# Attention and feed-forward on eight cores: two score tiles of the maximum pass move ahead of the reciprocals

## The chip, the cores and the metric

The kernel runs on the eight cores of one Trainium2 chip, one program on all of them, without any exchange between cores. Each core takes one of two batches and a quarter (256) of its 1024 tokens. The metric is the device time in microseconds (us) of the slowest core, from the first instruction of the program to the last and what lies around it.

## The reference, cut to what matters

```python
x = x + _L0_xattn_ref(_layernorm(x), ctx, ...)        # one head of 512, softmax over 2048 keys
x = x + _L0_ffn_ref(_layernorm(x), ...)               # LoRA experts, two of eight by the first token
# the part that the change touches: _L1_xattn_ref, 16 heads of 32, 2048 keys
q, k, v = split_heads(query @ Wq + bq), split_heads(key @ Wk + bk), split_heads(value @ Wv + bv)
logits = einsum('bhqd,bhkd->bhqk', q, k) * scale + mask * NEG
attn = softmax(logits, axis=-1)
out = merge_heads(einsum('bhqk,bhkd->bhqd', attn, v)) @ Wo + bo
x = x + out
x = x + _L1_ffn_ref(_layernorm(x), ...)               # 512 -> 128 -> 2048, gelu, -> 128 -> 512
```

## The kernel before

The program has three stages. The first computes the first attention, the experts, and the keys, values and queries of the second attention. The second, which the change touches, is the attention with 16 heads. The third is its output projection and the low-rank feed-forward network.

**The second stage** works in four quads of four heads (u = 0 to 3). Each quad needs two passes over its scores.

- The *first pass* finds each query's greatest score. TensorE computes a score tile of 128 queries by 512 keys into a bank of PSUM (line 1102), and VectorE reduces it to one maximum per query (`part_max`, line 1238). A quad has 4 heads x 2 query tiles x 4 key chunks = 32 such tiles. The tiles of quads 1 to 3 run in between the second pass of the quad before. They use three banks in turn, so a tile's matmul waits until VectorE has read the tile three places before it in the order (`first_read`). After the last tile of a quad VectorE computes the shift from the maxima (`shift_of`, lines 1182 to 1188), TensorE turns it (the "turn", line 1267), and VectorE moves it into the query tile (line 1193). The turn is one more member of the ring of three banks.
- The *second pass* has 16 steps per quad, one for each 128 keys. TensorE computes the scores of all four heads with the shift inside them (`second`, line 1296, four matmuls of 256 columns). ScalarE takes the exponential (line 1159, 1.03 us). TensorE multiplies with the values (`values`, line 1308, into PSUM bank `BOTH`). GpSimd adds the exponentials of two steps (`pair_sum`, line 1137), and TensorE sums that over the keys (`sum_pair`, line 1315).

Two steps are a **period**. There are 32 periods p, eight (`QP`) to a quad. TensorE's order in a period is fixed: `second(2p)`, place 0, `second(2p+1)`, place 1, `visit(p-1)` (the values of the two steps before and their pair's sum), place 2. The tiles of the first pass lie in places 0, 1 and 2. The tables `QUAD1_SLOTS` and `LATER_SLOTS` say how many lie in each: a key is the period counted from the start of the quad ahead (quad 2: period 8, quad 3: period 16), and the three numbers are the counts of the three places. Key -2 of quad 3 is thus period 14, and key 1 is period 17. `first_pass_order` deals the 32 tiles out in order, and puts the turn at the head of place 0 of the last period of the quad ahead (for quad 2's own turn period 15, for quad 1's period 7).

VectorE goes through the same order. In the period at key 1 (`INVERT_AT`) of quads 2 and 3 it also computes the four reciprocals of the sums of the quad that has just ended (line 1213, 64 columns each): one after each of the period's tiles, and any left over at the end of the period:

```python
            inverts = list(range(CHUNKS)) if p % QP == INVERT_AT and p >= QP else []
            for place in beside[p]:
                for x in place:
                    first(x)
                    if inverts:
                        invert(p // QP - 1, inverts.pop(0))
            for i in inverts:
                invert(p // QP - 1, i)
```

The first reciprocal waits until ScalarE has moved the quad's sums out of PSUM (`both_moved`, line 1151). GpSimd multiplies by them one period later (line 1143), and ScalarE adds the bias one period after that (line 1167).

The keys of a head are in one of ten slots. Heads 10 to 13 are loaded when quad 0's second pass has ended, and heads 14 and 15 when quad 1's has.

Of the kernel before, what the change touches and what calls it, by code (L numbers as in the profile page):

```python
# [284 lines left out]
def first_stage(nc, d, s, sh, m, sem):  # L285
# [528 lines left out]
    def tensor(pe):  # L814
# [65 lines left out]
        for step in ORDER:  # L880
# [104 lines left out]
            elif kind == "query1":  # L985
# [15 lines left out]
POOL_PAIRS = PERIODS - QP  # L1001
LED = 3
QUAD1_SLOTS = {p: (2, 2, 1) for p in range(6)}
LATER_SLOTS = {-2: (0, 1, 1), -1: (1, 1, 1), 0: (1, 1, 1), 1: (1, 2, 1), 2: (2, 2, 1), 3: (2, 2, 1), 4: (2, 2, 1),
               5: (2, 2, 1)}
TURN_PERIOD = QP - 1

# [1 line left out]
def first_pass_order():  # L1009
# [5 lines left out]
    for u in range(1, QUADS):  # L1015
        start = (u - 1) * QP
        tiles = [("tile", u, h, t, n) for h in range(HPQ) for t in range(QT) for n in range(NCH)]
        slots = QUAD1_SLOTS if u == 1 else LATER_SLOTS
        places = [(start + p, place) for p, counts in slots.items() for place, n in enumerate(counts) for _ in range(n)]
# [602 lines left out]
```

## Time and profile before

| | |
|---|---|
| time before, median of 3 runs | 343.18 us |
| the profiled execution's own time | 343.34 us |
| its span on the slowest core, from first to last instruction | 341.6 us |
| spans of the eight cores | 340.4 to 341.6 us |
| granted clock of TensorE, mean of each core | 0.998 to 1.000 |
| TensorE busy (matmuls), core 3 | 326.1 us, 95% |
| VectorE, ScalarE, GpSimd busy, core 3 | 222.7, 149.3, 116.8 us |

The profiled execution's time is 1.7 us above its span, and 0.16 us above the median. The rows are of core 3, whose span is the longest. The profile names the releaser of a wait by line. Line 1238 is VectorE's reading of a tile, and line 1102 is TensorE's tile.

### The profile page before, as it was taken

What the parts mean: (1) busy time and instruction counts of PE and PEld (TensorE: products, weight loads), DVE (VectorE), ACT (ScalarE), POOL (GpSimd) and SP (SyncE); (2) the same over time, 40 slices, a digit from 0 to 9 for tenths busy, and PEclk for the clock granted to TensorE, in tenths of its full rate; (3) what the DMA queues carried; (4) which work ended last, traced back from release to release, by engine and by line L of the source; (5) the groups of instructions that cost most, each with busy time, mean ns of one, the idle gap of its engine ahead of it and who ended that gap; (6) DMA issues with size and microseconds to landing.
All of it is one profiled execution on the core that took longest, in us unless ns stands there. A gap on an engine that the chain in (4) does not pass through costs nothing.

```text
span 341.6 us, 6286 instructions; the slowest of 8 cores (340.4 to 341.6 us)
## 1 busy us (share of the span) xinstructions
PE 326.1 (95%) x2373; PEld 256.1 (75%) x2373; DVE 222.7 (65%) x380; ACT 149.3 (44%) x234; POOL 116.8 (34%) x97
## 2 busy tenths in 40 slices
PE   2999999999998999999999999999999999999896
PEld 2888989898898988677888766666666666664795
DVE  5393843788739672634648898888887983885411
ACT  1383414404936361051321134465556565982463
POOL 6030300100792252570300007667657757200400
PEclk9999999999999999999999999999999999999999
DMA  7998998698999089850746118109506960000001
GB/s 166 305 310 295 123 229 260 158 170 206 132 279 244 31 175 223 196 113 0 160 103 146 50 54 187 38 15 231 128 2 149 319 183 0 2 2 0 4 16 48
DMA packets 24046, 46.56 MB, mean 136 GB/s; under 512 B 4778, under 2 KB 7850, under 8 KB 22332
## 3 DMA queue, kind: packets, MB, share of 16 engines
q1 hardware_dynamic: 23724, 46.14, 56.3%
q8 instruction: 20, 0.33, 0.5%
q14 instruction: 10, 0.08, 0.1%
q10 hardware_dynamic: 292, 0.01, 0.1%
HBM read 34.03 MB, written 8.93 MB: 126 GB/s over the span
## 4 chain that ended last, share of the span: by engine, by line
PE 76%; DMA 8%; DVE 7%; ACT 3%; issue 2%; POOL 2%; SPq 1%; DVEq 0%; ACTq 0%; POOLq 0%
PE ps L165 15%; PE ps L917 12%; PE ps L1102 9%; PE ps L1308 8%; PE ps L1296 8%; PE ps L877 7%; PE ps L951 5%; DMA scratch_k<-k_part 5%; PE ps L1315 3%; DMA w_k<-in_wk 3%; DVE part_max L1238 3%; PE ps L1509 2%; PE ps L1503 2%; PE ps L1473 2%; DVE inverse L1213 1%
## 5 line engine op out<-in xcount | busy, mean ns | idle before, releaser
L1159 ACT ACTIVATE exps<-ps 128x1024 f32<-128x1024 f32 x64 | 62.6, 1025 | 40.4 <-PE ps L1296 40.4
L1137 POOL TENSOR_TENSOR pair_sum<-exps,exps 128x1024 f32<-128x1024 f32 x24 | 57.2, 2384 | 65.4 <-ACT exps L1159 65.4
L1238 DVE TENSOR_REDUCE part_max<-ps 128x1 f32<-128x512 f32 x96 | 61.3, 681 | 12.6 <-PE ps L1102 12.2
L1102 PE MATMUL ps<-k_aug,q_aug 114*128 114x512 f32 x128 | 48.3, 430 | 1.8 <-DVE part_max L1238 0.9
L917 PE MATMUL ps<-w_kv,ctxT 128*128 128x512 f32 x192 | 48.5, 396 | 0.0
L165 PE MATMUL ps<-ctxT,w_kv 128*128 128x512 f32 x192 | 45.0, 392 | 0.0
L917 PEld LDWEIGHTS ps<-w_kv,ctxT 128*128 128x128 f32 x192 | 35.8, 188 | 8.5 <-issue 0.5
L1296 PEld LDWEIGHTS ps<-q_aug,k_aug 114*128 114x128 f32 x256 | 36.9, 188 | 6.8 <-issue 2.5
L165 PEld LDWEIGHTS ps<-ctxT,w_kv 128*128 128x128 f32 x192 | 35.6, 188 | 7.3
L1296 PE MATMUL ps<-q_aug,k_aug 114*128 114x256 f32 x256 | 40.2, 286 | 0.0
L1102 PEld LDWEIGHTS ps<-k_aug,q_aug 114*128 114x128 f32 x128 | 23.0, 188 | 16.1 <-DVE part_max L1238 12.0
L1308 PE MATMUL ps<-exps,v_sb 128*32 128x256 f32 x512 | 34.4, 385 | 0.0
L588 ACT ACTIVATE v_sb<-ps 128x512 f32<-128x512 f32 x16 | 9.6, 599 | 48.0 <-PE ps L917 48.0
L585 ACT ACTIVATE k_part<-ps,bk 128x512 fp32r<-128x512 f32 x16 | 10.9, 689 | 32.1 <-PE ps L165 19.2
L165 PE MATMUL ps<-folded,ctxT 128*128 128x258 f32 x192 | 23.9, 283 | 0.2 <-DVE k_part L737 0.2
L165 PEld LDWEIGHTS ps<-folded,ctxT 128*128 128x128 f32 x192 | 23.5, 189 | 0.7 <-DVE k_part L737 0.4
L737 DVE SCALAR_TENSOR_TENSOR k_part<-ps,bk,k_part 128x512 fp32r<-128x512 f32 x16 | 11.8, 740 | 18.7 <-ACT k_part L585 12.3
L785 DVE TENSOR_REDUCE early_max<-ps 128x1 f32<-128x1024 f32 x16 | 19.5, 1224 | 5.2 <-PE ps L1102 5.2
L1308 PEld LDWEIGHTS ps<-exps,v_sb 128*32 128x32 f32 x512 | 13.5, 109 | 12.4 <-issue 4.9
L951 PE MATMUL ps<-exps_high,ctx_high 128*128 128x258 f32 x64 | 18.3, 286 | 1.1 <-DVE ctx_low L758 1.1
L951 PE MATMUL ps<-exps_high,ctx_low 128*128 128x258 f32 x64 | 18.1, 282 | 0.0
L951 PE MATMUL ps<-exps_low,ctx_high 128*128 128x258 f32 x64 | 18.0, 282 | 0.0
(199 smaller groups left out, 491.5 us busy)
## 6 DMA issues: line engine op xcount, KB each, us to landing
k_aug<-scratch_k SPq DMA_DIRECT2D x48, 256.0 KB
scratch_k<-k_part SPq DMA_DIRECT2D x32, 256.0 KB, 8.7
stage<-in_ctxT SPq DMA_DIRECT2D x4, 1024.0 KB, 18.6
stage<-in_ctx SPq DMA_DIRECT2D x4, 1024.0 KB, 11.5
q_aug<-q_part SPq DMA_DIRECT2D x48, 32.0 KB, 1.9
k_aug<-rows SPq DMA_DIRECT2D x10, 128.0 KB
w_q_v<-in_wq0T SPq DMA_DIRECT2D x4, 256.0 KB, 6.7
w_k<-in_wk SPq DMA_DIRECT2D x1, 1024.0 KB, 11.3
```

The source lines that it names most:

```text
L165: last = nc.tensor.matmul(out, w, x, start=(k == 0), stop=(k == len(pairs) - 1))
L737: v.scalar_tensor_tensor(out=k_part[1][slot % K_SLOTS][:, :], in0=ps[:, bank(step), :], scalar=bk1[:, step[2]:step[2] + 1], in1=k_part[0][ ...
L785: v.tensor_reduce(m.early_max[:, i // 2, i % 2:i % 2 + 1], ps[:, at:at + 2, :].rearrange("p n k -> p (n k)"), AX_X, ALU.max).then_inc(dve_ ...
L877: last = mm(out, w, x, start=(k == 0), stop=(k == len(pairs) - 1))
L917: last = mm(out, w, x, start=(j == 0), stop=(j == len(pairs) - 1))
L951: last = mm(ps[:, c, 0:NT], rows[a][:, k, cols(c)], exps[b][:, k, :], start=(n + k + i == 0), stop=(n == NCH - 1 and k == CT - 1 and i == ...
L1102: return nc.tensor.matmul(out, q_aug[u][:, h, cols(t)], k_aug[(u * HPQ + h) % HEAD_SLOTS][:, n * 512:(n + 1) * 512], start=True, stop=True)
L1137: nc.gpsimd.tensor_tensor(pair_sum[j % 2][:, :, :], probs[2 * j % P_SLOTS][:, :, :], probs[(2 * j + 1) % P_SLOTS][:, :, :], ALU.add).then_ ...
L1159: nc.scalar.activation(probs[g % P_SLOTS][:, :, :].rearrange("p (a b) q -> p a (b q)", a=2), ps[:, at:at + 2, :], ACT.Exp).then_inc(exp_do ...
L1238: v.tensor_reduce(part_max[:, h * QT + t, n:n + 1], ps[:, bank, :], AX_X, ALU.max).then_inc(first_read, 1)
L1296: last = mm(ps[:, SECOND[g % 2] + h // 2, h % 2 * OWN:(h % 2 + 1) * OWN], k_aug[(u * HPQ + h) % HEAD_SLOTS][:, cols(kt)], q_aug[u][:, h, : ...
L1308: last = mm(ps[h * HD:(h + 1) * HD, BOTH, 0:OWN], v_sb[kt // CT][:, kt % CT, (u * HPQ + h) * HD:(u * HPQ + h + 1) * HD], probs[g % P_SLOTS ...
```

## The change

For quads 2 and 3 the 32 tiles are dealt out otherwise. Period key -2 gets one tile in place 0 where it had none. Key 0 gets two in place 1 where it had one. Key 1, the period of the reciprocals, loses one of its two tiles in place 1. Key 2 loses one of its two in place 0. Nothing else is altered: the number of tiles, their order among themselves, the ring of three banks, the second pass and quad 1's table (`QUAD1_SLOTS`) stay.

```diff
-LATER_SLOTS = {-2: (0, 1, 1), -1: (1, 1, 1), 0: (1, 1, 1), 1: (1, 2, 1), 2: (2, 2, 1), 3: (2, 2, 1), 4: (2, 2, 1),
+LATER_SLOTS = {-2: (1, 1, 1), -1: (1, 1, 1), 0: (1, 2, 1), 1: (1, 1, 1), 2: (1, 2, 1), 3: (2, 2, 1), 4: (2, 2, 1),
                5: (2, 2, 1)}
```

With three tiles in period key 1, the first three reciprocals each follow one of them, and the fourth follows the third.

## Rows read from the trace of the kernel before

**Rows 1.** The page's head and its part on engines: busy, share, instructions.

```profile
span 341.6 us, 6286 instructions; the slowest of 8 cores (340.4 to 341.6 us)
PE 326.1 (95%) x2373; PEld 256.1 (75%) x2373; DVE 222.7 (65%) x380; ACT 149.3 (44%) x234; POOL 116.8 (34%) x97
```

**Rows 2.** Groups of instructions: busy us, mean ns, idle before and its releasers.

```profile
L1238 DVE TENSOR_REDUCE part_max<-ps 128x1 f32<-128x512 f32 x96 | 61.3, 681 | 12.6 <-PE ps L1102 12.2
```

**Rows 3.** Waits of TensorE and its weight load, 200 to 300 us: total, times, longest.

```profile
PE ps L1102 <- DVE part_max L1238: 0.9, 2, 0.5
...
PEld ps L1102 <- DVE part_max L1238: 12.0, 34, 0.8
```

**Rows 4.** The chain that ended last, periods 9 and 10: start, us, what.

```profile
234.59 0.69 DVE part_max L1238
...
239.57 0.56 DVE part_max L1238
240.12 0.04 issue
240.17 0.50 PE ps L1102
```

**Rows 5.** Timeline of TensorE, periods 14 to 20: start, us, line, tiles [idle before].

```profile
253.94 1.12 PE L1296 MATMUL ps<-q_aug,k_aug 114*128 114x256 f32 x8
...
256.99 0.63 PE L1296 MATMUL ps<-q_aug,k_aug 114*128 114x256 f32 x4
...
260.36 0.63 PE L1296 MATMUL ps<-q_aug,k_aug 114*128 114x256 f32 x4
...
263.62 0.63 PE L1296 MATMUL ps<-q_aug,k_aug 114*128 114x256 f32 x4
...
266.78 0.50 PE L1102 MATMUL ps<-k_aug,q_aug 114*128 114x512 f32 x1
267.11 0.63 PE L1296 MATMUL ps<-q_aug,k_aug 114*128 114x256 f32 x4
...
268.51 0.40 PE L1102 MATMUL ps<-k_aug,q_aug 114*128 114x512 f32 x1
269.38 0.50 PE L1102 MATMUL ps<-k_aug,q_aug 114*128 114x512 f32 x1 [0.47 <-DVE part_max L1238]
...
271.58 0.64 PE L1296 MATMUL ps<-q_aug,k_aug 114*128 114x256 f32 x4
...
275.43 0.64 PE L1296 MATMUL ps<-q_aug,k_aug 114*128 114x256 f32 x4
```

**Rows 6.** Timeline of VectorE: the shift of quads 1 and 2, the turn, the reciprocals.

```profile
224.73 1.47 DVE L1185 TENSOR_SCALAR shift_hi<-row_max 128x8 fp32r<-128x8 f32 x1
...
255.08 0.17 DVE L1185 TENSOR_SCALAR shift_hi<-row_max 128x8 fp32r<-128x8 f32 x1
...
257.91 1.23 DVE L1193 TENSOR_TENSOR q_aug<-ps,block 16x1024 fp32r<-16x1024 f32 x1
...
265.24 0.55 DVE L1213 RECIPROCAL inverse<-bo 128x64 f32<-128x64 f32 x1
...
268.25 0.54 DVE L1213 RECIPROCAL inverse<-bo 128x64 f32<-128x64 f32 x1
268.70 2.41 DVE L1238 TENSOR_REDUCE part_max<-ps 128x1 f32<-128x512 f32 x4
```

**Rows 7.** Timeline of ScalarE: the sums of a quad are moved, period 17.

```profile
263.47 0.60 ACT L1151 ACTIVATE bo<-ps 128x512 f32<-128x512 f32 x1 [0.50 <-PE ps L1308]
```

**Rows 8.** Timeline of GpSimd: pair sums of periods 5, 13, 17 and 21.

```profile
223.80 2.38 POOL L1137 TENSOR_TENSOR pair_sum<-exps,exps 128x1024 f32<-128x1024 f32 x1 [1.45 <-ACT exps L1159]
...
252.80 2.38 POOL L1137 TENSOR_TENSOR pair_sum<-exps,exps 128x1024 f32<-128x1024 f32 x1 [1.46 <-ACT exps L1159]
...
266.30 2.40 POOL L1137 TENSOR_TENSOR pair_sum<-exps,exps 128x1024 f32<-128x1024 f32 x1 [0.87 <-ACT exps L1159]
...
281.99 2.39 POOL L1137 TENSOR_TENSOR pair_sum<-exps,exps 128x1024 f32<-128x1024 f32 x1 [1.45 <-ACT exps L1159]
```

**Rows 9.** Windows: PE, PEld, DVE, ACT, POOL busy, PEclk, DMA share, GB/s.

```profile
260.30:263.60 3.30, 3.30 (x36) 2.20 (x36) 2.23 (x4) 2.07 (x3) 2.31 (x2) 1.00 1.02 223
...
267.10:271.50 4.40, 3.92 (x38) 2.51 (x37) 4.01 (x8) 1.95 (x2) 3.29 (x2) 1.00 1.08 372
```

**Rows 10.** Timeline of TensorE in period 23, which has no tiles.

```profile
288.25 0.64 PE L1315 MATMUL ps<-pair_sum,ones 128*32 128x256 f32 x8 [0.34 <-POOL pair_sum L1137]
```

## The prediction

> **What bounds the kernel now.** I read the page's head first: TensorE is busy for 326.1 of 341.6 us [rows 1]. A step that only moves matmuls can at most win back idle time. Next come the waits of the second stage. TensorE itself stands idle for VectorE's reading of a tile only twice, 0.9 us in all. Its weight load waits 34 times, 12.0 us in all, but most of that is covered by the matmul still running [rows 3]. VectorE is no bound on average: it idles 12.6 us ahead of its tile reads [rows 2]. So the question is where those two stalls lie. The chain of waits shows one of them: at period 9 it leaves TensorE and runs from 234.59 to 240.17 us through VectorE's reads and reciprocals, then returns to TensorE's tile [rows 4]. The other is in period 18 (quad 3): TensorE's tile at 269.38 comes after 0.47 us of idleness, released by VectorE [rows 5]. In that window TensorE is busy for 3.92 of 4.40 us and VectorE for 4.01 [rows 9]. One place per quad, the period after the reciprocals, is bound by VectorE. Everywhere else TensorE's own work sets the pace.
>
> **What a period costs.** The starts of `second(2p)` in the TensorE timeline give the lengths of periods 14 to 19 [rows 5]: 3.05 (two tiles), 3.37 (three and a turn), 3.26 (three), 3.49 (four), 4.47 (five), 3.85 us (five). From three tiles to four is 3.49 - 3.26 = 0.23 us, and from two to three 0.21 us. I take 0.23. A five-tile period by that price is 3.72, so periods like 19 carry 0.13 us of stall, and period 18 carries 4.47 - 3.72 = 0.75.
>
> **The change, part by part, for quad 3** (quad 2 is the same eight periods earlier):
> - Period 14 gets a tile in an empty place: 3.05 + 0.23 = 3.28 us.
> - Period 15 keeps its content: 3.37.
> - Period 16 goes from three tiles to four: 3.49.
> - Period 17 goes from four to three: 3.26.
> - Period 18 goes from five to four: 3.49 if its stall goes, since four tiles cost that in period 17, which had no idle time.
>
> The sum is 16.89 us against 17.64 before (253.94 to 271.58) [rows 5], a gain of 0.75 us. The two tiles that move cost and save the same 0.23 each, so the whole gain is the stall. It has to be seen that no new stall takes its place.
>
> **The ledger of the ring.** Two prices of VectorE are needed. A reciprocal followed by a read starts 0.45 us ahead of it (268.25 to 268.70), and reads in a queue follow one another at (2.41 - 0.69) / 3 = 0.57 us [rows 6]. A read that waits for its matmul takes 0.69.
> - Why it stalls now: from the first reciprocal at 265.24 VectorE works without a gap to 268.70 + 2.41 = 271.11 [rows 6], and TensorE, at most three banks ahead, has no free one from 269.38 - 0.47 = 268.91 on [rows 5].
> - After: period 17 starts at 263.62 + 0.46 = 264.08 and period 18 at 264.08 + 3.26 = 267.34. Period 17's tile in place 2 now comes 3.16 us after the period's start with four tiles (266.78 - 263.62), so with three 2.93 us: at 267.01, done at 267.51 by its 0.50 [rows 5]. VectorE has read two tiles and done two reciprocals by then and is waiting; the read ends at about 268.2. Reciprocals three and four then fill to 269.15 or so.
> - Period 18's second tile in place 1 needs that read (it is three places behind). Its turn comes at 268.51 + 0.23 = 268.74. The margin is 0.5 us.
> - VectorE then reads the three tiles of places 0 and 1 from 269.15 at 0.57 each and is done at about 271.0. Place 2's tile, at 267.34 + 3.16 = 270.50, needs only the first of them (done by 269.8, margin 0.7). Period 19's second tile in place 0, at 270.83 + 0.47 + 0.23 = 271.53, needs the third (margin 0.5).
> - The moved tiles ahead: in period 16 the second tile of place 1 needs the read of period 15's place 2, which VectorE does as the matmul ends, some 0.5 us earlier. In period 14 the new tile comes while VectorE computes the shift, where the ring has free banks. The turn's move is now 257.91 to 259.14 [rows 6]; it and the quad's first second-pass step (260.36 [rows 5]) both slip by 0.23, so its slack of 1.2 us stays.
>
> **What else is passed.** No DMA and no queue but TensorE's and VectorE's changes its order. ScalarE's move of the sums ends at 264.07 [rows 7], and with period 16 longer by 0.23 and period 14 by 0.23 it ends at 264.53. The first reciprocal moves with its period to 265.24 + 0.46 = 265.70, so it doesn't wait. The reciprocals end 0.4 us later than now; GpSimd multiplies after its pair sum of period 18, which waits for that period's two exponentials (267.34, then two groups of matmuls of about 0.7 us and 1.03 us of ScalarE) and starts near 270, and so is not held up. The pair sum of period 17 (266.30 to 268.70 now [rows 8]) moves to about 266.5 to 268.9 and is used near 269.9: 1 us of cover, where period 18's shortening takes 0.75 of what there was. The keys of head 14 are first read in place 2 of period 18, before and after, because the 17th tile lies there in both orders. It comes 0.75 us earlier. They are released when period 15's second step is done, before 260.3; at the 223 GB/s of that stretch [rows 9] two heads (1.6 MB) land in some 7 us, near 268 at the latest, against 270.5. For each of these edits the cost is nothing; with the cover gone each would cost at most the 0.75 us it takes part in.
>
> What lies behind period 19 is a train of five-tile periods at 3.85 us, and after it steps paced by one another's ends, so they shift as one. For two quads: 2 x 0.75 = 1.50 us. The profiled execution (343.34 us) would come to 341.84. The median of the runs is 0.16 lower, so I forecast 343.18 - 1.50 = 341.7 us.
>
> **A rule that speaks against it.** In VectorE's rows a reciprocal at 268.25 lasts 0.54 us, yet the read behind it starts at 268.70, 0.09 us before it ends [rows 6]. The Trainium skill, VectorE: DVE Perf Modes, "The DRAIN you can't avoid", says the next operation does not start until the pipe is empty, and sends one to a later section for operations that may start earlier. By its first rule VectorE would be through period 18's tiles 0.4 us later, and the gain would be 0.6 instead of 0.75 per quad. The measured pitch decides, so the sum above stands.
>
> **The rivals.**
> - *The stall is halved, not removed.* VectorE still has four reciprocals and now fewer tiles of TensorE's to cover them. If period 17's place 2 read ends 0.5 us later than in my ledger, period 18 stalls again. For it: VectorE still does the same work in periods 17 and 18 but for two reads. Against it: three margins of 0.5 us and more, and durations that repeat to 0.02 us. It gives back about half, 0.37 per quad: 342.4 us.
> - *No change: another chain takes over.* In period 23, which has no tiles, TensorE waits for GpSimd's pair sum [rows 10]. If the path through exponential and pair sum were next in period 18, shortening it would win nothing. Against it: there TensorE has no tile to cover the 2.4 us of the pair sum; in period 18 four tiles, 0.92 us, remain. This gives 343.2 us. That the tables don't do what they say belongs here too; both deal out 32 tiles.
> - *Slower: the shift falls behind GpSimd.* One small operation of the shift took 1.47 us after quad 1 and 0.17 after quad 2 [rows 6]. It ended at 226.20, just as GpSimd's pair sum ended (223.80 + 2.38 = 226.18); after quad 2 it started at 255.08 and the pair sum ended at 255.18 [rows 8]. Its place is VectorE's shift in periods 14 and 22. If the altered phase puts it at the start of a pair sum, it waits up to 2.4 us, the turn comes late, and the second pass of the next quad stalls. The point from which this decides is the turn's slack of 1.2 us: 1.2 us lost for each of two quads, so 343.2 - 1.5 + 2.4 = 344.1 us. Against it: periods 13 and 21 come out of a train of equal periods, so the phase should be that of before (281.99 + 2.39 = 284.38 there). The Trainium skill, SBUF - State Buffer, "Who interferes with whom", says VectorE's tensor_scalar can hold a port that it shares with GpSimd, and whichever comes second is fully blocked; the 1.47 us row agrees. It says as well that tensor_reduce is never so held, so by it the moved reads don't create this.
>
> **How the numbers follow.** The forecast has a chance of 0.75, half the gain 0.12, no change 0.08, and slower 0.05. The likeliest case reaches from 341.2 to 342.1: runs of one kernel differ by some 0.1 to 0.2 (343.11, 343.18, 343.34), each period start is read to 0.02, and whether the 0.13 us stall of the five-tile periods changes is worth up to 0.13 per quad either way. With the halved stall the range is 341.0 to 342.8 and leaves 0.13 out. Two per cent is 6.9 us, about what a measurement of this kernel can tell from no change. No case comes near it: 0.01, 0.98 and 0.01.
>
> **What would show it.** The profile after should have no TensorE idle time ahead of line 1102 in periods 10 and 18; those periods should take 3.5 us in place of 4.47; periods 14, 16 and 17 should take 3.28, 3.49 and 3.26; the chain should stay on TensorE there; and period 19 should start 0.75 us earlier against period 14. The prediction is wrong if TensorE still shows an idle gap before a tile in periods 16 to 19, if the shift takes more than 0.2 us in periods 14 or 22, or if the time won by period 19 has gone again by period 24.

## The result and the profile after

| | before | after |
|---|---|---|
| median of 7 runs of each | 343.23 us | 341.93 us |
| all runs | 342.45 to 359.02 | 341.68 to 342.50 |
| profiled execution's span, slowest core | 341.6 | 340.1 |
| first step of period 0 to first step of period 31, median of eight cores | 103.43 | 101.93 |
| TensorE idle ahead of a tile for VectorE, period 6 to 22 | 0.9 us, twice | none |

The ratio of the times is 0.997, with a 95% interval of 0.9958 to 0.9983: 0.6 to 1.4 us faster. Executions that are some per cent slower than the rest are left out of every ratio: two of before near 359 us here, and one of the changed kernel at 384.52 us in the later rounds. The forecast was 341.7 us, a gain of 1.5, which this interval just misses; the rounds at the end of the experiments give 1.0 to 1.9. The second stage, which is all that the change touches, is shorter by 103.43 - 101.93 = 1.50 us, and that repeats on every core (101.89 to 101.98 after, 103.39 to 103.49 before). What lies ahead of the stage differs by more than that from core to core: period 0 starts at 200.5 to 202.1 us in the profile after. So the stage's length is the sharper measure. From the start of period 31 to the core's last instruction it is 36.10 us before and 36.09 after, median of eight cores, so nothing behind the stage gives the gain back.

The page's head and its part on engines, after (answering to [rows 1]):

```profile
span 340.1 us, 6286 instructions; the slowest of 8 cores (338.6 to 340.1 us)
...
PE 325.4 (96%) x2373; PEld 256.1 (75%) x2373; DVE 223.7 (66%) x380; ACT 149.1 (44%) x234; POOL 116.3 (34%) x97
```

The waits of TensorE (PE) and of its weight load (PEld) in the second stage, after. Of [rows 3] the first line is gone, while the second has hardly moved: 34 waits of the weight load as before, 11.3 us in all, the longest 0.4 where it was 0.8.

```profile
PE ps L1315 <- POOL pair_sum L1137: 0.3, 1, 0.3
...
PEld ps L1102 <- DVE part_max L1238: 11.3, 34, 0.4
```

The chain that ended last, periods 9 and 10, after. In [rows 4] it ran through VectorE for 5.6 us here. Now it stays on TensorE without a break:

```profile
234.66 0.43 PE ps L1102
235.09 0.47 PE ps L1296 x4
...
239.07 0.47 PE ps L1296 x4
239.54 0.46 PE ps L1102 x2
240.00 1.00 PE ps L1308 x16
```

TensorE's timeline on core 0, after, with the starts of periods 14 to 20 (answering to [rows 5], which are of core 3), and the pair of tiles in place 1 of period 18 that the ledger was about:

```profile
253.28 0.64 PE L1296 MATMUL ps<-q_aug,k_aug 114*128 114x256 f32 x4
...
256.56 0.63 PE L1296 MATMUL ps<-q_aug,k_aug 114*128 114x256 f32 x4
...
259.94 0.63 PE L1296 MATMUL ps<-q_aug,k_aug 114*128 114x256 f32 x4
...
263.44 0.63 PE L1296 MATMUL ps<-q_aug,k_aug 114*128 114x256 f32 x4
...
266.70 0.63 PE L1296 MATMUL ps<-q_aug,k_aug 114*128 114x256 f32 x4
...
267.86 0.63 PE L1102 MATMUL ps<-k_aug,q_aug 114*128 114x512 f32 x2
...
270.19 0.64 PE L1296 MATMUL ps<-q_aug,k_aug 114*128 114x256 f32 x4
...
274.03 0.63 PE L1296 MATMUL ps<-q_aug,k_aug 114*128 114x256 f32 x4
```

VectorE's timeline of the same stretch (answering to [rows 6]): it waits 0.29 us for the tile of place 2 of period 17, does two reciprocals behind it, and the three reads of period 18's places 0 and 1 follow. The rows at 254.43 and 282.87 are the shifts in periods 14 and 22:

```profile
254.43 0.17 DVE L1185 TENSOR_SCALAR shift_hi<-row_max 128x8 fp32r<-128x8 f32 x1
...
266.89 0.69 DVE L1238 TENSOR_REDUCE part_max<-ps 128x1 f32<-128x512 f32 x1 [0.29 <-PE ps L1102]
267.50 0.95 DVE L1213 RECIPROCAL inverse<-bo 128x64 f32<-128x64 f32 x2
268.37 1.81 DVE L1238 TENSOR_REDUCE part_max<-ps 128x1 f32<-128x512 f32 x3
270.38 3.19 DVE L1238 TENSOR_REDUCE part_max<-ps 128x1 f32<-128x512 f32 x5 [0.20 <-PE ps L1102]
...
282.87 0.17 DVE L1185 TENSOR_SCALAR shift_hi<-row_max 128x8 fp32r<-128x8 f32 x1
```

The lengths of periods 14 to 19 are then 3.28, 3.38, 3.50, 3.26, 3.49 and 3.84 us, against 3.28, 3.37, 3.49, 3.26, 3.49 and 3.85 in the prediction.

### The profile page after: what moved, and what is told of

It reads as the page before. It is cut to its first block, busy times and chain, and to the rows that moved or that the text cites. A ratio compares the mean times of both kernels' runs of the same rounds, so it can differ in the third digit from the quotient of the medians.

```text
span 340.1 us, 6286 instructions; the slowest of 8 cores (338.6 to 340.1 us)
## 1 busy us (share of the span) xinstructions
PE 325.4 (96%) x2373; PEld 256.1 (75%) x2373; DVE 223.7 (66%) x380; ACT 149.1 (44%) x234; POOL 116.3 (34%) x97
## 4 chain that ended last, share of the span: by engine, by line
PE 89%; DVE 4%; POOL 2%; issue 2%; ACT 1%; DMA 1%; SPq 0%; DVEq 0%; POOLq 0%; ACTq 0%
PE ps L165 21%; PE ps L917 12%; PE ps L1102 10%; PE ps L1296 9%; PE ps L1308 8%; PE ps L877 7%; PE ps L951 5%; PE ps L1315 4%; PE ps L894 3%; PE ps L1509 2%; PE ps L1503 2%; PE ps L1473 2%; PE ps L849 1%; DMA xs<-in_x 1%; POOL pair_sum L1137 1%
## 5 line engine op out<-in xcount | busy, mean ns | idle before, releaser
L1102 PEld LDWEIGHTS ps<-k_aug,q_aug 114*128 114x128 f32 x128 | 23.0, 188 | 14.5 <-DVE part_max L1238 11.3
```

The lines of the kernel that those rows point to most:

```text
L1102: return nc.tensor.matmul(out, q_aug[u][:, h, cols(t)], k_aug[(u * HPQ + h) % HEAD_SLOTS][:, n * 512:(n + 1) * 512], start=True, stop=True)
```

## The experiments

Eleven runs, all beside the kernel before. In these runs the granted clock of TensorE was lower in the first stage (8 tenths in most slices of the page's second part), and before takes 360 us beside them. In the second stage it was full in every run, and the periods that an edit didn't touch have the lengths of the first profiles to 0.03 us, but for period 0 (3.28 to 3.36). The times are compared with those of before on the same chip, and the periods directly. Period lengths are differences of starts of line 1296 (1295 to 1298 where an edit moved the lines), core 0.

**Which half of the change gives the gain?** The first run has only the move out of key 2:

```diff
-LATER_SLOTS = {-2: (0, 1, 1), ..., 2: (2, 2, 1), ...}
+LATER_SLOTS = {-2: (1, 1, 1), ..., 2: (1, 2, 1), ...}
```

> The kernel before, with only one half of the change: in quads 2 and 3 the tile leaves place 0 of key 2 for place 0 of key -2; keys 0 and 1 stay as before. Theory (a stall of the ring of three banks in the period behind the reciprocals, caused by the second tile of its place 0): periods 14 and 18 go to 3.28 and 3.49 us, 15 to 17 stay at 3.37, 3.26, 3.49, no idle time of TensorE ahead of line 1102 in periods 10 and 18. The whole gain, 0.75 us per quad, comes from this half: about 1.5 us off the time. Rival (VectorE has too many reads in the period of the reciprocals, and each half takes one away from the overload): half the gain, 0.37 per quad, and period 18 at 3.8 to 3.9 with a stall left.

Measured: periods 14 to 18 take 3.27, 3.37, 3.26, 3.50, 3.50 us, and the stage takes 101.96 against 101.93 for the whole change. The time was 358.90 us against 360.49 of before in one run each. VectorE's four reciprocals still alternate with four reads here, so the number of reads beside the reciprocals wasn't the trouble. VectorE's timeline and TensorE's at the start of period 18:

```profile
284.58 0.54 DVE L1212 RECIPROCAL inverse<-bo 128x64 f32<-128x64 f32 x1
285.03 1.82 DVE L1237 TENSOR_REDUCE part_max<-ps 128x1 f32<-128x512 f32 x3
```

```profile
283.45 0.63 PE L1295 MATMUL ps<-q_aug,k_aug 114*128 114x256 f32 x4
283.92 0.39 PE L1101 MATMUL ps<-k_aug,q_aug 114*128 114x512 f32 x1
284.15 0.63 PE L1295 MATMUL ps<-q_aug,k_aug 114*128 114x256 f32 x4
284.61 0.63 PE L1101 MATMUL ps<-k_aug,q_aug 114*128 114x512 f32 x2
285.17 1.07 PE L1307 MATMUL ps<-exps,v_sb 128*32 128x256 f32 x16
```

The second tile of place 1 starts while the last reciprocal is still running (it ends at 285.12), as the read that it needs came ahead of that. With a second tile in place 0 the same slot of the ring would need a read behind the reciprocals.

The second run has only the move out of key 1:

```diff
-LATER_SLOTS = {..., 0: (1, 1, 1), 1: (1, 2, 1), ...}
+LATER_SLOTS = {..., 0: (1, 2, 1), 1: (1, 1, 1), ...}
```

> The kernel before, with only the other half: the second tile of place 1 of key 1 goes to place 1 of key 0; keys -2 and 2 stay as before. Theory (the stall comes from the second tile of place 0 of key 2, while VectorE is still behind with the reciprocals): no gain. Period 16 goes to 3.49, period 17 to 3.26, and period 18 stays at 4.47 or goes up by about 0.1 us, because two reciprocals now lie together behind the last read of period 17; the time is that of before to 0.3 us. Rival (each half takes a read from the overload): 0.37 us per quad gained, period 18 near 4.1.

Measured: 3.04, 3.37, 3.50, 3.26 and 4.56 us, and the stage takes 103.59, which is 0.16 more than before and lies in periods 10 and 18 (4.56 us each, for 4.46 to 4.48). The time was 360.19 against 360.49, one run each, no difference at that resolution. TensorE's idle time ahead of the fourth tile of period 18 grew from [rows 5]'s 0.47 to 0.56, and VectorE shows why: it waits 0.29 us for the last tile, and two reciprocals lie together behind it.

```profile
283.76 0.69 DVE L1237 TENSOR_REDUCE part_max<-ps 128x1 f32<-128x512 f32 x1 [0.29 <-PE ps L1101]
284.37 0.95 DVE L1212 RECIPROCAL inverse<-bo 128x64 f32<-128x64 f32 x2
285.24 2.41 DVE L1237 TENSOR_REDUCE part_max<-ps 128x1 f32<-128x512 f32 x4
```

```profile
285.93 0.50 PE L1101 MATMUL ps<-k_aug,q_aug 114*128 114x512 f32 x1 [0.56 <-DVE part_max L1237]
```

**Are the reciprocals the cause, or the beginning of a quad?** Before's table, with the reciprocals moved:

```diff
-MOVE_AT, INVERT_AT, SCALE_AT, BIAS_AT = 0, 1, 2, 3
+MOVE_AT, INVERT_AT, SCALE_AT, BIAS_AT = 0, 3, 4, 5
```

> The kernel before with its own table, but the reciprocals two periods later (key 3 instead of 1), GpSimd's multiplication at 4 and the bias at 5. Theory (the reciprocals beside the tile reads make the stall): periods 10 and 18 fall from 4.47 to 3.85, and periods 11 and 12 (19 and 20) together take 0.6 to 1.2 us more than the 7.70 of before. Rival (the stall belongs to the quad's beginning, whatever VectorE does there): periods 10 and 18 stay at 4.47, and 11, 12, 19, 20 at 3.85.

Measured: period 10 takes 3.86 and period 18 3.84, so the stall has left them; periods 12 and 20 take 4.71 and 4.70, 0.85 more than before, and 11 and 19 are unchanged. The stall goes with the reciprocals. It is larger there than in period 18 before; that both periods have five tiles is the likely reason, which no run tests. Almost none of it counts as idle time of TensorE (the windows show 4.54 us busy of 4.71): tiles that wait behind one another are drawn out in the timeline, 1.09 us for two where 0.74 is usual. The idle times miss the stall; the starts of the periods don't.

```profile
283.33:287.17 3.84, 3.84 (x38) 2.55 (x37) 3.17 (x5) 1.95 (x2) 2.73 (x2) 1.00 1.08 364
291.02:295.73 4.71, 4.54 (x39) 2.62 (x38) 4.25 (x8) 2.05 (x2) 2.91 (x2) 1.00 0.81 216
```

```profile
292.94 1.09 PE L1102 MATMUL ps<-k_aug,q_aug 114*128 114x512 f32 x2
```

**How much margin is there after the change?** Each reciprocal twice:

```diff
             part = slice(i * OWN // CHUNKS, (i + 1) * OWN // CHUNKS)
+            v.reciprocal(m.downT[:, part], both[:, OWN:2 * OWN][:, part])
             v.reciprocal(inverse[:, part], both[:, OWN:2 * OWN][:, part]).then_inc(inverted, 1)
```

> The changed kernel with every one of the eight reciprocals of quads 0 and 1 (and the four of quad 2) done twice, the extra one into an unused tile: 4 x 0.45 = 1.8 us more of VectorE per quad in periods 9 and 17. Theory (after the change there are margins of 0.5 to 0.7 us, and a queue of VectorE costs TensorE only what goes beyond them): periods 17 to 19 take 0.6 to 0.9 us more than 3.26 + 3.49 + 3.85, with TensorE idle ahead of place 2 of period 18; the time is about that of the kernel before. Rival (VectorE's time adds to TensorE's one to one there): 1.8 us per quad, 3.6 us in all; rival (VectorE isn't the bound any more): nothing.

Measured: period 17 keeps its 3.26, 18 takes 3.91 and 19 takes 4.24, so 0.81 us more of TensorE for some 1.8 us more of VectorE (four reciprocals, each 0.41 to 0.46 behind its twin), within the expected 0.6 to 0.9. TensorE waits ahead of place 2 of period 18, as expected, while VectorE goes through eight reads in a row. The statement on the whole time missed: 362.02 us is 1.5 above before and not level with it. I had counted quads 0 and 1 only. The twelve reciprocals include quad 2's, which lie among VectorE's own pair sums of the last eight periods. Period 27 takes 3.67 us where it took 2.57, so 1.8 us more of VectorE cost 1.10 there, and TensorE waits 0.9 us for one of those sums. The whole stage takes 104.67, 1.24 more than before.

```profile
PE ps L1316 <- DVE pair_sum L1203: 0.9, 1, 0.9
```

In period 18, VectorE's eight reads and TensorE's tile of place 2:

```profile
286.58 4.80 DVE L1239 TENSOR_REDUCE part_max<-ps 128x1 f32<-128x512 f32 x8
```

```profile
287.26 0.51 PE L1102 MATMUL ps<-k_aug,q_aug 114*128 114x512 f32 x1 [0.31 <-DVE part_max L1239]
```

**Does it matter where the tiles go?** The same two tiles, put late in the quad:

```diff
-LATER_SLOTS = {..., 1: (1, 2, 1), 2: (2, 2, 1), ..., 4: (2, 2, 1), 5: (2, 2, 1)}
+LATER_SLOTS = {..., 1: (1, 1, 1), 2: (1, 2, 1), ..., 4: (2, 2, 2), 5: (2, 2, 2)}
```

> The two tiles leave keys 1 and 2 as in the change, but go to place 2 of keys 4 and 5 (two tiles each there, six in the period) and not ahead of the reciprocals. Theory (the gain is the stall that the second tile of key 2 had; where the tiles go costs 0.23 us each and what the ring of banks adds): periods 10 and 18 take 3.49, periods 12, 13, 20, 21 take 3.95 to 4.2, and second-stage time from period 6 to 22 falls by 0.35 to 0.75 us per quad. Rival (it is having the tiles read before the reciprocals, so that VectorE comes to them with an empty queue, that gives the gain): no gain or a stall of its own.

Measured: periods 10 and 18 take 3.50 and 3.49; periods 12 and 20 take 4.08 and 4.07; 13 and 21 take 4.33 and 4.34, a little more than I expected. From period 6 to 22 the stage falls from 58.53 to 57.54 us, 0.50 per quad. So two thirds of the gain are there without any tile moved ahead of the reciprocals. The last third needs places where a tile costs only its 0.23 us: the one in period 12 or 20 cost that, the one in period 13 or 21 cost 0.48. In the second six-tile period of a quad the tiles again wait for one another (0.89 us for two):

```profile
295.82 0.89 PE L1101 MATMUL ps<-k_aug,q_aug 114*128 114x512 f32 x2
```

**What is left.** The five-tile periods still held 0.13 us each. On the changed kernel:

```diff
-LATER_SLOTS = {..., 3: (2, 2, 1), 4: (2, 2, 1), 5: (2, 2, 1)}
+LATER_SLOTS = {..., 3: (1, 2, 2), 4: (1, 2, 2), 5: (1, 2, 2)}
```

> The changed kernel with the five-tile periods of keys 3, 4 and 5 dealt as (1, 2, 2) and not (2, 2, 1). Theory (each five-tile period still holds 0.13 us in which the second tile of place 0 waits for a bank; spread so that no tile needs a read less than 0.3 us old, it goes): periods 11 to 13 and 19 to 21 take 3.72 to 3.75 in place of 3.85, 0.6 to 0.8 us off the time of the changed kernel. Rival (the 0.13 is TensorE's own cost of five tiles): 3.85 stays.

Measured: those periods take 3.74 or 3.75 us, and the stage 101.26, 0.67 less than the changed kernel. The weight load waits 28 times for VectorE's reads and not 34. The same for quad 1, whose 29 tiles beside the second pass are dealt out again:

```diff
-QUAD1_SLOTS = {p: (2, 2, 1) for p in range(6)}
+QUAD1_SLOTS = {p: (1, 2, 1 if p == 0 else 2) for p in range(6)}
```

> As the run before, and quad 1's periods 0 to 5 as (1, 2, 1) and then five times (1, 2, 2), where they were (2, 2, 1). By the theory periods 2 to 4 go from 3.84 to 3.72 and period 1's 4.25 falls as the queue of VectorE at the start of the stage is cut, by 0.3 to 0.5; period 5 takes 3.72 in place of 3.50 as it now has the quad's last tile. In all 0.3 to 0.8 us off. Against it: the shift of quad 1 comes later and may be held longer behind GpSimd's pair sum.

Measured: periods 0 to 5 take 2.69, 3.88, 3.74, 3.77, 3.75 and 3.73 us, where they took 3.29, 4.25, 3.84, 3.84, 3.84 and 3.50; the stage takes 100.15, 1.11 less than the run before it and more than the 0.3 to 0.8 expected. I had not priced period 0, where a tile fewer in front of VectorE's queue gave 0.6, nor period 6, which fell by 0.12 to 3.26. The shift of quad 1 wasn't held: its step of 1.47 us in [rows 6] took 0.17.

```profile
241.96 0.17 DVE L1185 TENSOR_SCALAR shift_hi<-row_max 128x8 fp32r<-128x8 f32 x1
```

And one tile of quad 3 into period 22, which has none:

```diff
         slots = QUAD1_SLOTS if u == 1 else LATER_SLOTS
+        if u == QUADS - 1:
+            slots = {**LATER_SLOTS, 5: (1, 2, 1), 6: (0, 1, 0)}
```

> As the run before, and in quad 3 one tile of key 5 moves from place 2 to place 1 of key 6 (period 22), a period without tiles whose successor waits for GpSimd's pair sum. By the theory TensorE's 0.23 us for that tile are then hidden in that wait: period 21 falls from 3.72 to 3.50, periods 22 and 23 together (2.46 + 3.24) stay within 0.1. If the shift then comes too late for the turn, period 23 grows by 0.3 or more and it is a loss.

Measured: nothing gained, 100.17 us. Period 21 fell by 0.23, period 22 rose by 0.23 (2.69), 23 fell from 3.24 to 3.00 as TensorE's wait of 0.34 for the pair sum [rows 10] was filled, and period 24 rose from 2.57 to 2.80. The expectation stopped at period 23, one too early. GpSimd's sums show it: the one of period 22 starts at 298.02 and the next at 300.82, 0.42 idle between them where they lay 0.18 apart in the run before. In period 24 TensorE's matmuls on that next sum start at 303.26, 0.06 behind its end (300.82 + 2.38 = 303.20) and 1.09 behind the start of the values ahead of them, where 0.88 was enough in the run before. So the train of exponential and pair sum took the 0.23 back, though no idle time of TensorE shows it.

```profile
298.02 2.38 POOL L1139 TENSOR_TENSOR pair_sum<-exps,exps 128x1024 f32<-128x1024 f32 x1 [1.12 <-ACT exps L1161]
300.82 2.38 POOL L1139 TENSOR_TENSOR pair_sum<-exps,exps 128x1024 f32<-128x1024 f32 x1 [0.42 <-ACT exps L1161]
```

```profile
302.17 1.07 PE L1310 MATMUL ps<-exps,v_sb 128*32 128x256 f32 x16
303.26 0.64 PE L1317 MATMUL ps<-pair_sum,ones 128*32 128x256 f32 x8
```

**The times.** Five rounds of three kernels on one chip, with 9 runs of before and 4 of the third kernel. The changed kernel, key 2 alone, and the version with all five-tile periods as (1, 2, 2):

> The changed kernel again, beside the kernel before on one chip. The second stage, from period 0 to 31, is 1.50 us shorter in the profiles; the stage before it differs by over 1 us from core to core and run to run. Theory: the time falls by 1.5 us, and the interval holds it. Rival (something behind the second stage gives part of it back, as the first 1.3 us suggests): 1.0 to 1.3, with the interval under 1.5.

> The half of the change at key 2 alone. By the theory its time is that of the changed kernel to 0.2 us, some 1.5 us below before.

> The version with all five-tile periods dealt as (1, 2, 2). Its second stage is 3.28 us shorter than that of the kernel before (100.15 against 103.43) and 1.78 shorter than the changed kernel's. The time should fall by 3.3 us against before, 0.9%.

| kernel | median us | ratio to before | interval | stage, us |
|---|---|---|---|---|
| before | 360.64 | | | 103.43 (first profile) |
| changed | 359.06 | 0.9959 | 0.9946 to 0.9973 | 101.91 |
| key 2 alone | 358.84 | 0.9962 | 0.9948 to 0.9975 | 101.91 |
| all five-tile periods (1, 2, 2) | 357.08 | 0.9907 | 0.9894 to 0.9921 | 100.17 |

The changed kernel gains 0.0041 x 360.64 = 1.48 us (1.0 to 1.9), so 1.5 is held by the interval. The rival's 1.0 to 1.3 is held by it too; what speaks against the rival is the time from period 31 to the end, 36.07 us here for 36.10 before. Key 2 alone can't be told from the whole change. The third kernel gains 3.35 us against 3.3 expected and is the fastest.

## Why the prediction was right, and where not

- *What bounds the kernel.* Right: VectorE set the pace at one place per quad. Key 2 alone and the later reciprocals show that this was the stall behind the reciprocals and nothing that belongs to the quad's beginning.
- *The price of 0.23 us a tile and the sum.* Right to 0.01 us in each of periods 14 to 18. The stage is 1.50 us shorter, as summed. The 0.13 us of stall that it saw in each five-tile period is there as well: dealt out as (1, 2, 2) such a period takes 3.74, for the 3.72 of the price.
- *The ledger of the ring.* Right: the read of period 17's place 2 began 266.89 - 263.44 = 3.45 us after the period's start (267.51 - 264.08 = 3.43 forecast), period 18's second tile of place 1 didn't wait, and VectorE was through at 268.37 + 1.81 = 270.18, 0.01 before period 19 began, where the ledger had it 0.2 behind. The margins were real: 1.8 us more of VectorE cost 0.8. Less the 0.29 that VectorE waited for a tile, that leaves 0.7 absorbed, an estimate that fits the ledger's margin for place 2 of period 18.
- *The two parts of the change.* Here the prediction was too coarse. It took both moves as one and never asked what each gave. The move out of key 1 costs and saves 0.23 and leaves the stall as it is, or 0.09 us worse when alone; the whole 0.75 per quad comes from the tile that left place 0 of key 2. The same ledger, worked for each move by itself ahead of the runs, said so.
- *The cover of the pair sum.* Too large. The prediction let period 17's pair sum slip by 0.2 us while its period slips by 0.46. It started 266.12 - 263.44 = 2.68 us after the period's start, as before (266.30 - 263.62), and ended at 268.51, 0.80 ahead of its use at 269.31, where 1 us was forecast. TensorE didn't wait, so this cost nothing.
- *The reads in a queue.* VectorE took three in 1.81 us, so they followed at (1.81 - 0.69) / 2 = 0.56 us, and two reciprocals took 0.95, the second beginning before the first had ended. The first rule of the Trainium skill, VectorE: DVE Perf Modes, "The DRAIN you can't avoid", is that the next operation does not start until the pipe is empty, and these rows disagree with it. The gain of 0.6 per quad that the prediction put beside the rule can't be decided by the measured 0.75: it isn't worked out there, and 0.4 us more of VectorE is less than each of the ledger's margins.
- *The rivals.* No stall was left in period 18 (the halved gain), no other chain came up there (no change), and the shift's small step took 0.17 us in periods 14 and 22, as it had (slower). The chain of exponential and pair sum did set a limit, but only in the last periods, where the run with a tile in period 22 met it.
- *The range.* Here luck had a part. The prediction took runs of one kernel to differ by 0.1 to 0.2 us, from three numbers. The five runs of before that count span 0.96 us (342.45 to 343.41) and those of the changed kernel 0.82, so a median could have fallen outside 341.2 to 342.1 with the mechanism right. The proof is in the periods, not in the 341.93.

## What to carry to other kernels

Where a busy engine waits for a less busy one at one place only, take the ring's order and write down which read each matmul needs. Here a matmul that needed a read behind the side work stalled, and one that needed a read ahead of it didn't. Take one item away at that place, not several around it, and put it where the price is its own time. Measure by the starts of equal periods; the idle times missed most of the stall when the work waited in small pieces (0.17 of 4.71 us idle, in a period 0.85 longer).

## What the runs showed of the hardware

In the experiments the granted clock of TensorE in the first stage was lower than before with the same first stage: 0.81 from 20 to 170 us on all eight cores of the last run, and 0.83 in the window from 0 to 150 us on core 0 of another, against 1.00 (2.4 GHz) before. The time was 17 us longer. The second stage ran at 1.00 in all. What made the difference wasn't looked for.

```profile
0.00:150.00 150.00, 142.31 (x792) 128.59 (x793) 84.53 (x152) 55.63 (x98) 37.60 (x53) 0.83 0.72 193
```

That row is the first window of the run with a tile in period 22; the last three columns are the clock, the share of the DMA engines and GB/s.
